# Hough sums of a vision kernel in three chunks of ten angles instead of four chunks of row residues

## The chip, the cores and the metric

One Trainium2 chip; the program runs on its 8 cores, each of which computes what all images need and writes the output of its own image. The metric is the device time of the slowest core in microseconds.

## What is computed

The batch is 8 images x of 128 channels, 32 x 32 pixels, all in float32. Cut to what matters:

```python
y = conv1x1(x, W_to)                                   # 128 -> 32 channels
total = maximum(vote.sum(axis=0), 1)                   # vote: 1024 pixels x (89 rho rows * 30 angles), 0 or 1
ht = einsum('bcp,pq->bcq', relu(y), vote) / total      # Hough sums
z = relu(batchnorm(conv over 9 rho rows(ht)))          # statistics over the whole batch
iht = einsum('bcq,pq->bcp', relu(z), vote) / 32        # back to the image
h2 = conv3x3(concat(y, iht))                           # 64 -> 32 channels
x1 = batchnorm(x + conv1x1(h2, W_from))                # 32 -> 128 channels
out = haar bands of x1, fused, gated by a spatial and a channel map, projected, back to pixels
```

The votes are a fixed pattern for which the program is laid out; it looks at the votes that it was given in every run, and has a slow path behind a flag for others.

## The kernel before

**Votes and chunks.** Pixels stand in 8 groups of 128 (16 rows by 8 columns of the image each). Rho rows are taken in 12 blocks of 4 (RB = 4); block number and residue t name a row. Since the pixels of a group meet only some blocks, each pair of chunk and group keeps a range of blocks (KEPT, line 53). The chunks (NCH) are the four residues; chunk c, group k keeps b - a blocks of 30 angles each. The kept columns are one array, votec, loaded in half chunks (load_votes, line 404) into raw, and rounded into ring by ScalarE or VectorE (ROUND_ACT and ROUND_DVE, lines 142 and 143). What is not kept is the rest, loaded in 15 pieces and only looked at for values outside the pattern (the looks); look(c), line 1071, looks at the kept votes.

**Products.** The images are two groups g of 4 images x 32 channels. relu(y) is transposed (transposes_r) and split into a high and a low part, rT. hough(g, t), line 540, sums 2 parts x 8 pixel groups = 16 products into one bank, at columns a * 30 to b * 30. vote_totals, line 572, sums the votes themselves with 32 small products after all Hough sums of group 0. Each bank is copied to ht by ScalarE (t = 0, 2) or VectorE (t = 1, 3) (ht_act, ht_dve). spread(g), line 560, moves channels so that the residue becomes part of the partition; ht_norm divides by total; ht4_hi and ht4_lo split; rho_conv(b), line 583, does the convolution over rho for one image of each partition quarter in 9 products.

**The way back.** Normalized z is transposed (transposes, line 662; each waits for zT_lo of two before), split by ScalarE (zT_hi) and VectorE (zT_lo), and back(g, n, banks), line 674, multiplies with the transposed votes, tiles_first and tiles_later, which VectorE rounds (round_tiles) between the zT_lo. tiles_later take ring's place and are issued once all Hough sums are done.

**Order.** Each engine has one hand-written list with semaphores. SP issues nearly all loads on one queue: wto, image 0, vec, images 1 to 3, votes, w_rho, images 4 to 7, w3, wfrom, then, once votes are rounded and looked at, tiles_first and pieces. TensorE's list for this stretch is at lines 614 to 641: group 0's projection, transposes, four Hough chunks, totals, spread, rho products 0 and 1, projection of group 1, rho 2, transposes, rho 3, group 1's four chunks, spread, rho 4 to 7. keep_clock (line 526) issues products whose result nobody reads (fillers); WARM_SPREAD and WARM_L1 (line 114) say how many stand after each spread and in the gate part of the tail.

## Time and profile before

| | us |
|---|---|
| median of 3 runs | 133.38 (132.99 to 135.2) |
| profiled execution, device time | 131.97 |
| its span, slowest core | 130.2 |
| TensorE busy | 112.3 (86%) |
| VectorE busy | 64.3 (49%) |
| ScalarE busy | 55.2 (42%) |

The page gives busy time by engine, a picture of the span in 40 slices, DMA queues, the chain that ended last, and groups of instructions. A matmul's duration in it includes its latency, so that neighbours overlap; the spacing of starts is what a product costs in a row of them. A float32 product that is not of the rounded kind (fp32r) shows as two.

### The profile page before, as it was taken

The page shows a single profiled execution, that of the slowest core. Times are in us where ns is not written, and L with a number is a line of the kernel's source. Part 1 is how long each engine was busy: PE and PEld are TensorE (multiplying, and loading weights), DVE is VectorE, ACT ScalarE, POOL GpSimd, SP SyncE. Part 2 cuts the span into 40 slices and gives each one's busy share as a digit, 9 for nine tenths or more (in the row PEclk, how much of TensorE's full clock was granted, in tenths as well). Part 3 has the DMA queues.
Part 4 walks back from the last instruction along what each step waited for, and adds up shares of the span by engine and source line. Part 5 has one row for each costly group of instructions (what it writes and reads, how often), then busy time and mean ns, then how long its engine had stood idle before and what let it go on. Part 6 is the DMA issues. An engine that isn't in the chain of part 4 may idle for free.

```text
span 130.2 us, 2813 instructions; the slowest of 8 cores (128.8 to 130.2 us)
## 1 busy us (share of the span) xinstructions
PE 112.3 (86%) x1177; PEld 78.0 (60%) x1177; DVE 64.3 (49%) x146; ACT 55.2 (42%) x101; POOL 18.4 (14%) x47
## 2 busy tenths in 40 slices
PE   6669997979999979989999999999978798897700
PEld 4212596749599949735588868856633235684500
DVE  0033776498653065859993700050027997323480
ACT  0040656525561124357992420091022998732500
POOL 7400000000000000000000000001039100391390
PEclk9999999999999999999999999999999999999995
DMA  4799999999999999999999991000000000000004
GB/s 25 205 335 267 301 315 268 366 348 215 210 201 193 381 374 203 211 206 225 343 399 351 295 316 43 5 0 5 5 0 0 5 0 0 0 0 0 5 8 166
DMA packets 6485, 22.12 MB, mean 170 GB/s; under 512 B 1109, under 2 KB 1501, under 8 KB 6109
## 3 DMA queue, kind: packets, MB, share of 16 engines
q1 hardware_dynamic: 6325, 21.77, 58.3%
q8 instruction: 11, 0.18, 0.6%
q10 hardware_dynamic: 144, 0.13, 0.3%
q14 instruction: 5, 0.04, 0.1%
HBM read 21.37 MB, written 0.52 MB: 168 GB/s over the span
## 4 chain that ended last, share of the span: by engine, by line
PE 55%; DMA 11%; DVE 9%; issue 7%; ACT 6%; SPq 5%; POOL 3%; POOLq 1%; DVEq 0%
PE psum L684 14%; PE psum L608 13%; DMA raw<-votec 11%; PE psum L597 7%; PE psum L555 7%; SPq L407 3%; ACT devs L983 3%; PE psum L529 3%; PE psum L670 2%; PE psum L754 2%; PE psum L520 1%; PE psum L769 1%; SPq L411 1%; DVE zst L1138 1%; POOL lifted L373 1%
## 5 line engine op out<-in xcount | busy, mean ns | idle before, releaser
L555 PE MATMUL psum<-ring,rT 128*128 128x180 f32 (+4 forms) x128 | 16.0, 280 | 1.1 <-ACT ring L848 1.0
L555 PEld LDWEIGHTS psum<-ring,rT 128*128 128x128 f32 x128 | 15.1, 191 | 1.9 <-issue 1.5
L597 PE MATMUL psum<-ht,w_rho_r 128*128 128x360 f32 (+1 forms) x72 | 13.1, 334 | 0.8 <-ACT ht L848 0.7
L597 PEld LDWEIGHTS psum<-ht,w_rho_r 128*128 128x128 f32 x72 | 11.9, 188 | 2.4 <-issue 2.0
L529 PE MATMUL psum<-rT 128*128 128x512 f32 x37 | 11.5, 426 | 1.5 <-DVE X L1268 1.4
L492 POOL PARTITION_ALL_REDUCE inexact<-rest x1 | 0.6, 564 | 83.8 <-ACT image_piece L880 83.8
L684 PE MATMUL psum<-tiles_later,zT 120*128 120x512 f32 (+2 forms) x64 | 11.6, 336 | 0.0
L684 PEld LDWEIGHTS psum<-tiles_later,zT 120*128 120x128 f32 x64 | 9.8, 189 | 1.4
L608 PE MATMUL psum<-pad,w 32*32 32x512 f32 x288 | 10.5, 599 | 0.0
L983 ACT ACTIVATE devs<-X,small 128x1024 f32<-128x1024 f32 x8 | 9.2, 1151 | 2.3 <-DVE small L1273 2.3
L520 PE MATMUL psum<-X,wto 128*32 128x512 f32 x32 | 8.4, 597 | 2.0 <-DMA X<-x 2.0
L608 PE MATMUL psum<-pad_i,w 32*32 32x512 f32 x288 | 10.1, 596 | 0.0
L1268 DVE SCALAR_TENSOR_TENSOR X<-psum,vec,X 128x1024 f32<-128x1024 f32 x8 | 9.8, 1279 | 0.6 <-PE psum L738 0.6
L529 PEld LDWEIGHTS psum<-rT 128*128 128x128 f32 x37 | 6.4, 189 | 6.1 <-DVE X L1268 4.5
L529 PE MATMUL psum<-ones 128*128 128x256 f32 (+1 forms) x20 | 7.8, 531 | 1.0 <-POOL ones L466 1.0
L608 PEld LDWEIGHTS psum<-pad_i,w 32*32 32x32 f32 x288 | 6.5, 103 | 3.1 <-issue 0.3
L684 PE MATMUL psum<-tiles_first,zT 120*128 120x512 f32 x32 | 7.9, 398 | 0.0
L684 PEld LDWEIGHTS psum<-tiles_first,zT 120*128 120x128 f32 x32 | 5.8, 188 | 2.9 <-ACT zT L848 0.8
L848 ACT ACTIVATE ring<-raw 128x720 fp32r<-128x720 f32 (+3 forms) x5 | 4.1, 814 | 7.8 <-DMA raw<-votec 7.8
L880 ACT ACTIVATE image_piece<-image_piece 128x1040 f32<-128x1040 f32 x7 | 7.4, 1060 | 0.0
L848 ACT ACTIVATE ht<-htm 128x360 fp32r<-128x360 f32 x8 | 3.9, 501 | 7.8 <-DVE htm L1128 7.8
L908 ACT ACTIVATE z<-psum,vec 128x420 f32<-128x420 f32 x8 | 4.9, 612 | 5.2 <-PE psum L597 3.7
(166 smaller groups left out, 152.3 us busy)
## 6 DMA issues: line engine op xcount, KB each, us to landing
image_piece<-rest SPq DMA_DIRECT2D x9, 520.0 KB, 13.1
X<-x SPq DMA_DIRECT2D x8, 512.0 KB, 12.6
back_piece<-rest SPq DMA_DIRECT2D x4, 520.0 KB, 12.1
tiles_first_in<-votet SPq DMA_DIRECT2D x1, 1920.0 KB, 18.8
raw<-votec SPq DMA_DIRECT2D x4, 360.0 KB, 11.1
tiles_later_in<-votet SPq DMA_DIRECT2D x1, 1320.0 KB, 14.1
tiles_later_in<-votet SPq DMA_DIRECT2D x1, 1200.0 KB, 18.4
raw_piece<-rest SPq DMA_DIRECT2D x2, 520.0 KB, 14.9
```

The costliest lines, as they stand in the source:

```text
L407: sp.dma_start(half_of(raw, c, half), ins["votec"][:, a:b]).then_inc(sem(f"votes_in{c}_{half}"), 16)
L520: mm = nc.tensor.matmul(bank[Y_BANKS[h]][CW * j:CW * j + CW, :], wto[:, :], X[:, J * g + j, 512 * h:512 * h + 512], start=True, stop=True, ...
L529: nc.tensor.matmul(o, weights, data, start=True, stop=True)
L555: mm = nc.tensor.matmul(bank[HOUGH_BANKS[g][t]][:, a * NTH:b * NTH], rT[:, l, k, g, :], votes_of(ring, t, k), start=(k == 0 and l == 0), s ...
L597: mm = nc.tensor.matmul(o[:, c0:c0 + n], w_rho_r[:, wl, s, :], ht4[:, hl, b, ZSEG - n:ZSEG], start=first, stop=(s == 2 and hl == 1))
L608: mm = nc.tensor.matmul(bank[4 + j][CW * q:CW * q + CW, :], w3[CW * j:CW * j + CW, part, tap, :], image[CW * j:CW * j + CW, g, HP * h + dy ...
L684: return nc.tensor.matmul(bank[banks + r][:, a * BR * BC:b * BR * BC], zT[0:WROWS, g, n, l, t, :, :].rearrange("p j c -> p (j c)"), tiles_ ...
L848: return nc.scalar.activation(o, i, ACT.Copy)
L880: nc.scalar.activation(pieces[SLOTS[i]][:, :], pieces[SLOTS[i]][:, :], ACT.Abs, accum_out=rest[:, NCH + n:NCH + n + 1]).then_inc(sem("act_ ...
L908: nc.scalar.activation(z[:, b, :], bank[Z_BANKS[b]][:, 0:ZSEG], ACT.Identity, bias=vec[:, V_BFILT:V_BFILT + 1]).then_inc(sem("z_sb"), 1)
L983: nc.scalar.activation(devs[:, i % 2, :], v_of(i), ACT.Square, bias=small[:, 20:21], accum_out=vsq[:, i:i + 1]).then_inc(sem("vsq"), 1)
L1268: V.scalar_tensor_tensor(v, psum[:, o:o + 2, :], vec[:, V_BFROM:V_BFROM + 1], v, ALU.add, ALU.add, accum_out=vsum[:, i:i + 1]).then_inc(se ...
```

## The change

- The chunks are three thirds of the angles (NCH = 3, TH = 10). A chunk and pixel group keep one range of blocks for all four residues, and one product writes all four: four runs in the bank, 120 columns apart. A group has 3 x 16 Hough products in place of 4 x 16.
- votec and the rest are laid out anew. The tiles of the way back keep their old sets.
- vote_totals(u) is per chunk: 32 products each, written in runs of 10 columns with stride 30. For group 0 the order is Hough 0, totals 0, Hough 1, totals 1, totals 2, Hough 2.
- ScalarE rounds each first half, VectorE each second; rT_lo(0), looks and copies on VectorE are reordered around them. VectorE copies one chunk of sums (u = 1), ScalarE two. ScalarE rounds the rho weights before it copies Hough sum 2, no longer after.
- wto and vec are issued from ScalarE's queue ahead of everything there, no longer from SP's.
- Fillers: after the first spread 2 instead of 3; in the gate part 1 instead of 2 and 2 instead of 4.

```diff
@@ -45,7 +45,8 @@
 SEG = NBLK * NTH
 NOUT = NBLK + 2
 ZSEG = NOUT * NTH
-NCH = RB
+NCH = 3
+TH = NTH // NCH
 BR, BC = 16, 8
 NR, NC = HH // BR, WW // BC
 
...
@@ -54,10 +55,10 @@
     angle = np.arange(NTH) * (np.pi / 2 / NTH)
     i, j = np.meshgrid(np.arange(HH), np.arange(WW), indexing="ij")
     rho = (j[:, :, None] - (WW - 1) / 2) * np.cos(angle) + ((HH - 1) / 2 - i[:, :, None]) * np.sin(angle)
-    row = np.round(rho).astype(int).reshape(NR, BR, NC, BC, NTH).transpose(0, 2, 1, 3, 4).reshape(KP, -1) + REACH
+    row = np.round(rho).astype(int).reshape(NR, BR, NC, BC, NTH).transpose(0, 2, 1, 3, 4).reshape(KP, -1, NTH) + REACH
     kept = []
-    for t in range(RB):
-        met = [r[r % RB == t] // RB for r in row]
+    for u in range(NCH):
+        met = [r[:, TH * u:TH * u + TH] // RB for r in row]
         span = [[int(m.min()), int(m.max()) + 1] for m in met]
 
         span[int(np.argmin([a for a, _ in span]))][0] = 0
...
@@ -70,12 +71,12 @@
 
 CHOFF, KOFF = [], []
 _o = 0
-for _t in range(RB):
+for _u in range(NCH):
     CHOFF.append(_o)
     KOFF.append([])
-    for _a, _b in KEPT[_t]:
+    for _a, _b in KEPT[_u]:
         KOFF[-1].append(_o)
-        _o += (_b - _a) * NTH
+        _o += (_b - _a) * RB * TH
 CHOFF.append(_o)
 KH = KP // 2
 NREST = KP * NQ - CHOFF[-1]
...
@@ -111,7 +127,7 @@
 assert all(met_columns(*TILES[0], r) == (0, NC) for r in range(NR))
 
 TOTCOLS = -(-SEG // 32) * 32
-WARM_START, WARM_RT, WARM_SPREAD, WARM_V, WARM_NORM, WARM_L1 = 4, 1, (3, 2), 3, 11, (1, 1, 3, 2, 4)
+WARM_START, WARM_RT, WARM_SPREAD, WARM_V, WARM_NORM, WARM_L1 = 4, 1, (2, 2), 3, 11, (1, 1, 3, 1, 2)
 CUT_ROWS = 12
 
 CUT_NORM = NPIX // 2
...
@@ -119,7 +135,8 @@
 FUSED_BANKS, SUM_BANKS = (0, 6), (3, 5)
 
 Y_BANKS, RT_BANKS = (0, 1), (4, 5, 2, 3)
-HOUGH_BANKS = ((2, 3, 4, 5), (4, 5, 0, 1))
+HOUGH_BANKS = ((2, 3, 4), (4, 5, 0))
+SPREAD_BANKS = ((2, 3, 4, 5), (4, 5, 0, 1))
 TOTAL_BANK, ZAGG_BANK = 6, 0
 Z_BANKS = (7, 6, 7, 6, 6, 7, 2, 3)
 
...
@@ -139,8 +156,8 @@
 
 NORMALIZE = ((2,), (3, 4, 5), (), (), (), ())
 
-ROUND_ACT = ((0, 0), (2, 0), (2, 1), (3, 0), (3, 1))
-ROUND_DVE = ((0, 1), (1, 0), (1, 1))
+ROUND_ACT = ((0, 0), (1, 0), (2, 0))
+ROUND_DVE = ((0, 1), (1, 1), (2, 1))
 
 Y_FIRST, Y_STATS, Y_LAST, Y_BACK = 1, (1, 1), 1, (2, 1, 1)
 
...
@@ -406,11 +428,8 @@
                 b = CHOFF[c + 1] if half else KOFF[c][KH]
                 sp.dma_start(half_of(raw, c, half), ins["votec"][:, a:b]).then_inc(sem(f"votes_in{c}_{half}"), 16)
 
-            sp.dma_start(wto[:, :], ins["wto_t"]).then_inc(sem("wto_in"), 16)
             for b in range(J):
                 sp.dma_start(X[:, b, :], ins["x"][b]).then_inc(sem(f"x_in{b}"), 16)
-                if b == 0:
-                    sp.dma_start(vec[:, :], ins["vecs"]).then_inc(sem("vec_in"), 16)
             for c in range(NCH):
                 for half in range(2):
                     load_votes(c, half)
...
@@ -537,22 +556,24 @@
                     if k % 4 == 3:
                         mm.then_inc(sem("rT_ps"), 1)
 
-            def hough(g, t):
-
-                if g and t == 0:
+            def hough(g, u):
+
+                if g and u == 0:
                     pe.wait_ge(sem("ht_norm"), J)
-                if g and t == 2:
+                if g and u == 2:
                     pe.wait_ge(sem("y_sb"), 4)
+                out_ = bank[HOUGH_BANKS[g][u]][:, 0:RB * NBLK * TH].rearrange("p (t q) -> p t q", t=RB)
                 for l in range(2):
-                    if l or t >= 2:
+                    if l or u == 2:
                         pe.wait_ge(sem("rT_lo"), 2 * g + 2)
                     for k in range(KP):
                         if l == 0 and k % KH == 0:
                             pe.wait_ge(sem("rT_hi"), 2 * g + 1 + k // KH)
                         if g == 0 and l == 0 and k % KH == 0:
-                            wait_rounded(pe, t, k // KH)
-                        a, b = KEPT[t][k]
-                        mm = nc.tensor.matmul(bank[HOUGH_BANKS[g][t]][:, a * NTH:b * NTH], rT[:, l, k, g, :], votes_of(ring, t, k),
+                            wait_rounded(pe, u, k // KH)
+                        a, b = KEPT[u][k]
+                        mm = nc.tensor.matmul(out_[:, :, a * TH:b * TH], rT[:, l, k, g, :],
+                                              votes_of(ring, u, k).rearrange("p (t q) -> p t q", t=RB),
                                               start=(k == 0 and l == 0), stop=(k == KP - 1 and l == 1),
                                               skip_group_check=True)
                 mm.then_inc(sem("hough_ps"), 1)
...
@@ -561,23 +582,27 @@
 
 
                 pe.wait_ge(sem("ht_act"), 2 * g + 2)
-                pe.wait_ge(sem("ht_dve"), 2 * g + 2)
+                pe.wait_ge(sem("ht_dve"), g + 1)
                 for j in range(J):
                     for t in range(RB):
-                        mm = nc.tensor.matmul(bank[HOUGH_BANKS[g][j]][CW * t:CW * t + CW, 0:SEG],
-                                              ident[CW * j:CW * j + CW, CW * j:CW * j + CW], ht[CW * j:CW * j + CW, t, :],
+                        mm = nc.tensor.matmul(bank[SPREAD_BANKS[g][j]][CW * t:CW * t + CW, 0:SEG],
+                                              ident[CW * j:CW * j + CW, CW * j:CW * j + CW], ht[CW * j:CW * j + CW, t, :, :],
                                               start=True, stop=True, tile_position=(CW * j, CW * t), skip_group_check=True)
                     mm.then_inc(sem("spread_ps"), 1)
 
-            def vote_totals():
+            def vote_totals(u):
 
                 pe.wait_ge(sem("consts"), 1)
+                for half in range(2):
+                    wait_rounded(pe, u, half)
                 for k in range(KP):
-                    for c in range(NCH):
-                        a, b = KEPT[c][k]
-                        mm = nc.tensor.matmul(bank[TOTAL_BANK][CW * c:CW * c + CW, a * NTH:b * NTH], ones_half[:, :],
-                                              votes_of(ring, c, k).bitcast(BF16)[:, 1::2], start=(k == 0), stop=(k == KP - 1),
-                                              tile_position=(0, CW * c), skip_group_check=True)
+                    a, b = KEPT[u][k]
+                    n = (b - a) * TH
+                    for t in range(RB):
+                        mm = nc.tensor.matmul(by_third(bank[TOTAL_BANK][CW * t:CW * t + CW, 0:SEG], u)[:, a:b, :],
+                                              ones_half[:, :], votes_of(ring, u, k)[:, n * t:n * t + n].bitcast(BF16)[:, 1::2],
+                                              start=(u == 0 and k == 0), stop=(u == NCH - 1 and k == KP - 1),
+                                              tile_position=(0, CW * t), skip_group_check=True)
                 mm.then_inc(sem("total_ps"), 1)
 
             def rho_conv(b):
...
@@ -619,9 +644,12 @@
             transposes_r(0)
             warm_ones = lambda n: keep_clock(n, bank[7][:, 0:256], ones[:, :], ones[:, 0:1].to_broadcast([128, 256]))
             warm_ones(WARM_RT)
-            for t in range(RB):
-                hough(0, t)
-            vote_totals()
+            hough(0, 0)
+            vote_totals(0)
+            hough(0, 1)
+            vote_totals(1)
+            vote_totals(2)
+            hough(0, 2)
             spread(0)
             warm_ones(WARM_SPREAD[0])
             pe.wait_ge(sem("w_rho_r"), 2)
...
@@ -847,6 +875,8 @@
             def copy(o, i):
                 return nc.scalar.activation(o, i, ACT.Copy)
 
+            act.dma_start(wto[:, :], ins["wto_t"]).then_inc(sem("wto_in"), 16)
+            act.dma_start(vec[:, :], ins["vecs"]).then_inc(sem("vec_in"), 16)
             act.wait_ge(sem("vec_in"), 16)
 
             act.wait_ge(sem("l1_var"), 2)
...
@@ -889,9 +919,10 @@
                 act.wait_ge(sem("r_done"), i + 1)
                 to_pad(i, "y_sb", func=ACT.Identity, bias=vec[:, V_BTO:V_BTO + 1])
 
-            def ht_act(g, t):
-                act.wait_ge(sem("hough_ps"), RB * g + t + 1)
-                copy(ht[:, t, :], bank[HOUGH_BANKS[g][t]][:, 0:SEG]).then_inc(sem("ht_act"), 1)
+            def ht_act(g, u):
+                act.wait_ge(sem("hough_ps"), NCH * g + u + 1)
+                copy(ht[:, :, :, TH * u:TH * u + TH], hough_of(g, u)) \
+                    .then_inc(sem("ht_act"), 1)
 
             def ht4_hi(b):
                 act.wait_ge(sem("ht_norm"), b + 1)
...
@@ -915,11 +946,10 @@
             y_to_pad(1)
             round_votes(*ROUND_ACT[1])
             ht_act(0, 0)
-            for c, half in ROUND_ACT[2:]:
-                round_votes(c, half)
-            ht_act(0, 2)
+            round_votes(*ROUND_ACT[2])
             act.wait_ge(sem("w_rho_in"), 16)
             copy(w_rho_r[:, 0, :, :], w_rho[:, :, :]).then_inc(sem("w_rho_r"), 1)
+            ht_act(0, 2)
             for b in range(3):
                 ht4_hi(b)
             z_out(0)
...
@@ -1156,21 +1188,20 @@
 
             relu_y(0)
             relu_y(1)
+            rT_lo(0)
             round_votes(*ROUND_DVE[0])
-            rT_lo(0)
             rT_lo(1)
-            for c, half in ROUND_DVE[1:]:
-                round_votes(c, half)
             look(0)
+            round_votes(*ROUND_DVE[1])
+            look(1)
             ht_dve(0, 1)
-            for c in range(1, NCH):
-                look(c)
-            ht_dve(0, 3)
+            round_votes(*ROUND_DVE[2])
+            look(2)
             dve.wait_ge(sem("w_rho_r"), 1)
             V.tensor_tensor(w_rho_r[:, 1, :, :], w_rho[:, :, :], w_rho_r[:, 0, :, :].bitcast(F32),
                             ALU.subtract).then_inc(sem("w_rho_r"), 1)
             dve.wait_ge(sem("consts"), 1)
-            dve.wait_ge(sem("total_ps"), 1)
+            dve.wait_ge(sem("total_ps"), NCH)
             link(V.transpose(totalT[:, :], bank[TOTAL_BANK][:, 0:TOTCOLS]))
             link(V.tensor_scalar(tot_col[:, :], totalT[:, ::32], 1.0, None, ALU.max))
             link(V.reciprocal(tot_col[:, :], tot_col[:, :]))
```

## Rows read from the trace of the kernel before

**Rows 1.** The page: span, granted clock and DMA activity in 40 slices of 3.25 us.

```profile
span 130.2 us, 2813 instructions; the slowest of 8 cores (128.8 to 130.2 us)
PEclk9999999999999999999999999999999999999995
DMA  4799999999999999999999991000000000000004
```

**Rows 2.** The chain of waits in order of time: start us, us, what.

```profile
3.52 0.74 SPq L407
...
8.29 14.58 DMA raw<-votec
...
22.89 0.79 ACT ring L848
...
23.82 1.59 PE psum L555 x12
...
28.04 0.55 DVE htm L1128
...
29.26 3.25 PE psum L597 x18
...
38.45 7.18 PE psum L555 x64
...
71.12 0.88 PE psum L670 x8
```

**Rows 3.** Timeline of SP's first issues: start us, duration us, queue, line.

```profile
0.73 0.38 SPq L409 DMA_DIRECT2D wto<-wto_t  x1
...
1.16 0.42 SPq L411 DMA_DIRECT2D X<-x  x1
```

**Rows 4.** DMA issues, window 3.5 to 4.28: count, KB, us from issue to landing.

```profile
raw<-votec SPq DMA_DIRECT2D x1, 360.0 KB, 10.4
```

**Rows 5.** Timeline of the early path, single operations: start, duration, engine, line, shape.

```profile
15.23 0.54 DVE L1117 CAST ring<-raw 128x720 fp32r<-128x720 f32 x1 [0.44 <-DMA raw<-votec]
...
19.66 0.45 ACT L848 ACTIVATE ht<-psum 128x360 f32<-128x360 f32 x1
...
22.96 0.93 DVE L1077 SCALAR_TENSOR_TENSOR z<-raw 128x735 uint16<-128x735 uint16 x1 [0.74 <-DMA raw<-votec]
...
25.33 0.86 PE L578 MATMUL psum<-ring,ones_half 128*32 128x240 bf16 x32
...
25.88 0.55 DVE L1170 TENSOR_TENSOR w_rho_r<-w_rho,w_rho_r 128x384 fp32r<-128x384 f32 x1
```

**Rows 6.** Timeline of TensorE's products back to the image, second group.

```profile
75.69 3.93 PE L684 MATMUL psum<-tiles_first,zT 120*128 120x512 f32 x16
...
79.46 5.61 PE L684 MATMUL psum<-tiles_later,zT 120*128 120x128 f32 x32
```

**Rows 7.** Timeline from the second group's spread to its rho products.

```profile
46.33 0.90 PE L567 MATMUL psum<-ht,ident 32*32 32x360 f32 x32 [0.72 <-DVE ht L1124]
...
47.20 0.97 DVE L1128 TENSOR_TENSOR htm<-psum,total 128x360 f32<-128x360 f32 x2 [1.01 <-PE psum L567]
...
48.32 6.28 PE L597 MATMUL psum<-ht,w_rho_r 128*128 128x420 f32 x36
```

**Rows 8.** Timeline of VectorE around the last tiles of the transposed votes.

```profile
64.48 1.50 DVE L1143 CAST tiles_later<-tiles_later_in 120x2560 fp32r<-120x2560 f32 x1 [0.18 <-DMA tiles_later_in<-votet]
...
68.58 1.29 DVE L1233 TENSOR_TENSOR zT<-psum,zT 120x512 fp32r<-120x512 f32 x2 [0.27 <-ACT zT L848]
```

**Rows 9.** Timeline of the gate products near the end.

```profile
118.90 0.14 ACT L1006 ACTIVATE hid<-psum 8x1 f32<-8x1 f32 x1
...
119.39 0.60 PE L779 MATMUL psum<-hid,w2t 8*128 8x1 f32 x4
...
120.23 0.35 DVE L1309 TENSOR_SCALAR chout<-spat,chm 128x256 f32<-128x256 f32 x1 [1.69 <-ACT chm L1008]
...
120.96 1.89 PE L784 MATMUL psum<-chout,proj 128*128 128x256 f32 x8
```

More of the change, by code:

```diff
@@ L92, with met_blocks @@
 TILES = [(w, t) for w in WORDER for t in range(RB)]
+def met_blocks():
+    angle = np.arange(NTH) * (np.pi / 2 / NTH)
+    i, j = np.meshgrid(np.arange(HH), np.arange(WW), indexing="ij")
+    rho = (j[:, :, None] - (WW - 1) / 2) * np.cos(angle) + ((HH - 1) / 2 - i[:, :, None]) * np.sin(angle)
+    row = np.round(rho).astype(int).reshape(NR, BR, NC, BC, NTH).transpose(0, 2, 1, 3, 4).reshape(KP, -1) + REACH
+    spans = []
+    for t in range(RB):
+        met = [r[r % RB == t] // RB for r in row]
+        spans.append([(int(m.min()), int(m.max()) + 1) for m in met])
+    return spans
+MET = met_blocks()
 def met_columns(w, t, r):
-    met = [q for q in range(NC) if KEPT[t][NC * r + q][0] < WBLK * (w + 1) and KEPT[t][NC * r + q][1] > WBLK * w]
+    met = [q for q in range(NC) if MET[t][NC * r + q][0] < WBLK * (w + 1) and MET[t][NC * r + q][1] > WBLK * w]
     return (met[0], met[-1] + 1) if met else (0, 0)
@@ L214, in hough_haar_program @@
         raw = at("raw", [128, CHOFF[-1]], F32, r_raw)
-        assert WINOFF[1] + PIECE <= CHOFF[-1] and NTILE - WINOFF[1] <= CHOFF[-1]
         tile_bufs = []
@@ L634, in _ @@
             rho_conv(3)
-            for t in range(RB):
-                hough(1, t)
+            for u in range(NCH):
+                hough(1, u)
             spread(1)
@@ L1195, in _ @@
             ht_dve(1, 1)
-            ht_dve(1, 3)
             ht_norm(J)
```

39 lines of the change are left out of this document (24 added, 15 removed).

## Prediction

> **What bounds the kernel now.** I read the page first: its span, its row of the granted clock and its row of DMA activity [rows 1]. The clock row is at its top tenth until the last slice, so TensorE ran at 2.4 GHz throughout; the DMA row is at 9 from the third slice to the 24th, that is from 6.5 to 78 us. Nearly all loading is one unbroken stream on SP's queue. Two things therefore set time early: the stream, until the votes are there, and TensorE behind it.
>
> Then the chain of waits in order of time [rows 2]. It is DMA until the last half chunk of votes lands (8.29 + 14.58 = 22.87 us), then ScalarE rounds it, TensorE does the last Hough products, and through copies, totals, spread and division the chain reaches the rho products at 29.26. From there it is mostly TensorE: 64 Hough products of the second group take 7.18 us, and the transposes of L670 stand in it too, ready to run as soon as TensorE is. Last I read the issues at the start [rows 3], one issue with its landing [rows 4], and the timeline in five places: single operations of the early path [rows 5], the products back to the image [rows 6], the way from spread to rho products [rows 7], and where a faster TensorE would meet the stream [rows 8] and the fillers [rows 9].
>
> **Columns.** Working KEPT out by both versions: before, the four chunks hold 1440, 1470, 1470 and 1470 columns (5850); after, the three hold 1520, 1760 and 1960 (5240). Votes shrink by 610 columns x 512 B = 0.312 MB, from 2.995 to 2.683 MB. A piece of the rest grows from 1040 to 1080 columns, 0.020 MB each; 15 pieces give back all that the votes save. The tile columns for the way back do not change.
>
> **A. The votes land earlier.** The first image is issued at 1.16 us, behind wto at 0.73 [rows 3]. With wto and vec on ACT's queue it can go at 0.73: 0.43 us. This step issues two DMAs on ACT's queue, ahead of ACT's own wait for vec; ACT has nothing else to do until vec is there, vec is wanted only by small norms, and wto must be there only when the first image is. Bound from below: nothing, if the stream does not start sooner. The rate: the first half chunk lands at 3.52 + 10.4 = 13.92, the last at 22.87 [rows 2, 4]; the seven between carry 2.995 - 0.369 = 2.626 MB in 8.95 us, 293 GB/s. So 0.312 MB are worth 1.06 us. The last votes land at 22.87 - 0.43 - 1.06 = 21.4 us.
>
> **B. From the last votes to the rho products.** Before: 29.26 - 22.87 = 6.39 us [rows 2]. After, the last half chunk (960 columns) is rounded on VectorE. A cast of 720 columns takes 0.54 [rows 5], so 0.72; hop 0.14 (23.68 to 23.82 [rows 2]). Then totals of chunk 2, 32 matmuls: 32 took 0.86 with about four times the columns each [rows 5]; bounds 0.2 (columns alone) and 0.86 (count alone), I take 0.7, nearer the count. The totals' wait is new: it asks for both halves of chunk 2, and all 16 products of that chunk are queued behind it, where before only 12 ran after the last rounding [rows 2]. Then these 16 Hough products, 1.95 (16 at 112 ns and a bit for the wide ones, part C), a copy on ScalarE of 480 columns at 0.45 per 360 [rows 5], 0.60, hop 0.14. From the spread's first matmul to the first division 47.20 - 46.33 = 0.87 and on to the rho products 48.32 - 47.20 = 1.12 [rows 7]. Sum 0.72 + 0.14 + 0.7 + 1.95 + 0.6 + 0.14 + 0.87 + 1.12 = 6.24, some 0.15 less than before. The division also needs the totals' chain: VectorE looks at 980 pairs (0.93 for 735 [rows 5], so 1.24), subtracts w_rho and runs the four small steps, 28.04 - 25.88 = 2.2 us before [rows 2, 5]; that ends 0.72 + 1.24 + 2.2 = 4.2 after landing, under the spread's 0.72 + 0.14 + 0.7 + 1.95 + 0.6 + 0.14 + 0.87 = 5.1. So VectorE's totals, the end of the path before, are covered; they come into view only if they slip by 0.9 us. The earlier totals (0 and 1) lie in TensorE's wait for votes. Filler three is dropped in a gap that waits anyway: nothing. The copy of chunk 1 now stands ahead of the last rounding on VectorE; by my landings (20.4 for chunk 1's products, 21.1 for the copy's end) it is 0.3 us clear of the votes.
>
> **C. The Hough products of the second group.** Nothing waits for DMA there. Its 64 products take 7.18 us [rows 2], 112 ns each, for 183 columns on average. Wide products: 16 of 512 columns in 79.46 - 75.69 = 3.77 us, 236 ns [rows 6], 0.46 ns a column. 183 columns at that rate would be 85 ns, so the 112 look like a floor per weight load. The 32 products after them agree: 16 of 512 leave 5.61 - 3.77 = 1.84 us for 16 of 128 and 256 columns, 115 ns [rows 6]. After: 48 products, most at 160 to 240 columns and so at the floor (112 ns), six of 280 at 129: 48 x 112 + 6 x 17 = 5.5 us against 7.18, **1.65 us** saved. Bound: if time went by columns alone, 10,480 / 11,700 x 7.18 = 6.43, only 0.75 saved.
>
> By the Trainium skill ("TensorE: Matmul & The Clock Gate", LDWEIGHTS) a load takes its columns over 1.2 GHz whatever its rows, which as an estimate is 107 ns for 128; the row's 112 agrees, and by the page alone the 48 products would be some 5.1 us.
>
> **D. The stream meets the faster TensorE.** By now TensorE is 0.43 + 1.06 + 0.15 + 1.65 = 3.3 us ahead. The last tiles are ahead by less: in a stream without gaps a landing moves only with the start and the bytes before it, 0.43 + (0.312 - 6 x 0.020) / 0.293 = 1.1 us. Before, they landed at 64.48 (VectorE waited 0.18 us for them); their cast, two looks and then zT_lo(2) follow, with 0.27 us to spare at 68.58 [rows 8]. Each look covers 1080 columns instead of 1040; at the 0.93 us for 735 of [rows 5] that is 0.05 us each, 0.1 together. After: VectorE is free at 68.31 - 1.1 + 0.1 = 67.3, zT_lo(2) ends at 68.0, plus hop 68.1; the transposes want to start at 71.12 - 3.3 = 67.8 [rows 2]. With a little more at zT_lo(3), I take **0.5 us lost**. Bounds: 0, if the stream gains 1.6; 1.6, if it gains nothing (0.5 + 1.1).
>
> **E. Fewer fillers at the tail.** hid is written at 118.90 + 0.14 = 119.04; with a hop of 0.14 the product could start at 119.18, it starts at 119.39 behind two fillers: 0.2. chout ends at 120.58 and its products start at 120.96 behind four fillers: with the hop, 0.25 [rows 9]. Sum 0.45 us; nothing else waits for them.
>
> **Sum.** 0.43 + 1.06 + 0.15 + 1.65 - 0.5 + 0.45 = 3.24, so 3.2 us. The profiled execution took 131.97 with a span of 130.2; it would be 128.8 with a span of 127.0. The three timed runs have their median at 133.38, 1.4 above the profiled one; taken off that, **130.2 us**.
>
> **Rivals.**
> *The stream holds it (tiles late).* If the start does not move and the rate drops, the landings stay and D costs 1.6, A loses 0.43: gain 1.7, 131.7 us. For it: the gapless DMA row [rows 1]. Against: the bytes do shrink before the tiles.
> *Products cost by columns.* C gives 0.75, so the sum is 0.9 worse, 131.1 us; TensorE then reaches the tiles 0.9 later and D's 0.5 shrinks, 130.6 at best; I put it at 130.9. Against it: 115 ns for the narrow ones in [rows 6].
> *The clock falls.* With fewer fillers, TensorE pauses longer between the gate products, and the four last pairs of products run at 1.2 GHz: their 1.89 us [rows 9] double on a path of which ScalarE covers part; about 1.2 us: 131.4 us. For it: the stretch is a string of short products that each wait for another engine [rows 9]. Against: the clock never moved before the last slice [rows 1].
> *Scattered sums (the other side).* Each Hough product now writes its bank in four pieces, 120 columns apart, and each total in runs of ten. No row shows a product that writes with gaps. If such writes run at half speed, 0.92 ns a column instead of 0.46, a product of 218 columns costs 201 ns: 48 x 201 = 9.6 us instead of 5.5, and 16 on the early path 16 x (245 x 0.92) = 3.6 instead of 1.95. That is 5.8 us worse, 0.5 returned by D: 130.2 + 5.3 = 135.5 us. It decides from (3.2 + 0.5) / 64 = 58 ns more per product. The Trainium skill ("PSUM — Partial Sum Buffer", Specifications) says that any non-contiguous access slows matmuls significantly; by that rule this rival holds, though the pieces here are 40 to 70 columns long.
>
> **Chances.** Forecast 0.55 (its own range 129.2 to 130.9); stream 0.13; columns 0.12; clock 0.09; scattered 0.07, half of it over 2% slower; less or nothing from the start, by itself, 0.04. The 80% range reaches from all extras (D nothing, totals 0.2, a little more from the stream) at 129.0 to 132.2, past the stream case with another 0.5 for the clock. A measurement here tells some 2% (2.67 us, so 130.71) from no change. Faster 0.56: the forecast but for its upper end, and the better half of the columns case. Slower: about half of the scattered case, 0.04. Same: the other 0.40.
>
> **What would show it.** The last votes' rounding starts at about 21.4 us; the first rho product of group 0 at 27.6; 48 products in about 5.5 us after the second transposes; a wait of VectorE for tiles_later of over 1 us, and a short stall of the transposes at 68; the clock row at 9 to the end. Products of 160 to 240 columns above 130 ns would make C wrong; rounding after 22 would make A wrong.

## The result, and the profile after

The changed kernel takes 135.78 us (median of 10 runs, 134.11 to 136.69), the kernel before 133.47 (median of 10 on the same chips): ratio 1.0148, 95% interval 1.009 to 1.0205. It is 1.5% slower, where I had forecast 130.2 us. Here and below, a ratio leaves out the executions that took over 1.5% longer than the kernel's fastest or had one die slow, and a median keeps them, so the two can differ by some tenths of a per cent. The profiled execution took 135.41, with spans from 130.2 to 133.5 us; the slowest core is core 7.

The page of the changed kernel, the three rows that answer to [rows 1]; a slice is 3.34 us here:

```profile
span 133.5 us, 2857 instructions; the slowest of 8 cores (130.2 to 133.5 us)
PEclk9999999999999999998559999999999999999586
DMA  2899999999999999999999492000000000000004
```

The clock row is new: two slices at 5 in the middle (from 63.4 us on) and one near the end. Nothing of that kind stood in [rows 1].

The chain of waits of the changed kernel in order of time (start us, us, what), against [rows 2]:

```profile
22.16 2.10 PE psum L575 x16
...
27.18 3.29 PE psum L622 x18
...
36.42 5.49 PE psum L575 x48
...
44.56 3.30 PE psum L622 x18
...
57.57 2.21 PE psum L633 x57
59.79 3.08 issue
62.86 1.93 PE psum L633 x7
64.79 6.10 PE psum L712 x16
70.90 0.88 PE psum L698 x8
```

The rho products of the first group begin at 27.18 (29.26 before), the second group's 48 Hough products take 5.49 us (64 took 7.18), and its rho products begin at 44.56 (48.32 in [rows 7]). Until here all came as forecast: TensorE is 3.76 us ahead, slowest core against slowest core. Then L633, the step of the 3x3 convolution ahead of back(0,0), breaks off after 57 of 64 products; 3.08 us of "issue" follow, time in which the engine waited for nothing that the profile shows; seven products, then 16 at half clock. The same stretch of the kernel before, on its core 7 (timeline: start, us, engine, line):

```profile
61.02 2.35 PE L608 MATMUL psum<-pad,w 32*32 32x512 f32 x64
63.30 3.95 PE L684 MATMUL psum<-tiles_first,zT 120*128 120x512 f32 x16
67.08 1.04 PE L670 MATMUL psum<-ident,z 128*120 128x128 f32 x8
```

From the step's first product to the transposes it was 67.08 - 61.02 = 6.1 us; now 70.73 - 57.50 = 13.2 by the same view. Of the 7.2 us lost, 3.1 are the standstill, 2.2 the 16 products (6.0 instead of 3.8 us), and most of the rest the seven products (1.9 us, where 7/64 of 2.35 would be 0.26). This one place turns a lead of 3.5 us into a lag of 3.65, and the core ends 3.7 us after its counterpart (133.5 against 129.8). All eight cores show the gap, 2.8 to 4.1 us from the 57th product's start to the 58th's.

Where TensorE was when it stopped: counting each weight load, product and semaphore record of TensorE as one, the gap comes after exactly 1211 of them on every core. (Records are counted from 0, so that record 1211 is the first behind the gap.) Queue q8, whose kind is "instruction", carried 11 packets of 16 KB in this execution, and one of them ends shortly before TensorE goes on. Two windows of the DMA view of core 7, 54 to 59.5 us and 59.5 to 61.5 us (queue, kind: packets, MB, share of the engines' time):

```profile
q1 hardware_dynamic: 167, 1.19, 96.9%
q14 instruction: 1, 0.01, 0.6%
...
q1 hardware_dynamic: 107, 0.43, 97.0%
q8 instruction: 1, 0.02, 4.3%
```

No packet of q8 begins in the 5.5 us ahead of the gap, and one in it, while the loading stream on q1 holds 97% of the 16 engines. 256 records before the stop, at record 955, TensorE was at 54.14 us. So the packet began 5.7 us after that record, and TensorE went on 1.6 us after the packet was in.

### The profile page after: what moved, and what is told of

Same layout as the page of the kernel before. It is cut to its first block, busy times and chain, and to the rows that moved or that the text cites. A ratio compares the mean times of both kernels' runs of the same rounds, so it can differ in the third digit from the quotient of the medians.

```text
span 133.5 us, 2857 instructions; the slowest of 8 cores (130.2 to 133.5 us)
## 1 busy us (share of the span) xinstructions
PE 114.2 (85%) x1204; PEld 76.7 (57%) x1204; DVE 63.4 (47%) x142; ACT 55.1 (41%) x99; POOL 18.4 (14%) x47
## 4 chain that ended last, share of the span: by engine, by line
PE 63%; issue 9%; DVE 8%; ACT 7%; DMA 7%; POOL 3%; SPq 1%; POOLq 1%; DVEq 0%
PE psum L712 16%; PE psum L633 14%; PE psum L575 8%; PE psum L622 7%; DMA X<-x 7%; PE psum L539 4%; ACT devs L1013 3%; PE psum L698 2%; PE psum L548 2%; ACT ht L876 2%; PE psum L782 2%; PE psum L588 1%; PE psum L797 1%; POOL lifted L395 1%; PE psum L554 1%
## 5 line engine op out<-in xcount | busy, mean ns | idle before, releaser
L633 PE MATMUL psum<-pad,w 32*32 32x512 f32 x288 | 12.3, 610 | 3.1 <-issue 3.1
L575 PE MATMUL psum<-ring,rT 128*128 128x200 f32 (+3 forms) x96 | 12.3, 282 | 0.3 <-DVE ring L1148 0.3
L548 PE MATMUL psum<-rT 128*128 128x512 f32 x34 | 10.8, 428 | 1.5 <-DVE X L1298 1.4
L575 PEld LDWEIGHTS psum<-ring,rT 128*128 128x128 f32 x96 | 11.5, 190 | 0.6 <-ACT rT L876 0.4
L712 PE MATMUL psum<-tiles_first,zT 120*128 120x512 f32 x32 | 10.2, 482 | 0.0
L633 PE MATMUL psum<-pad_i,w 32*32 32x512 f32 x288 | 10.1, 596 | 0.0
L712 PEld LDWEIGHTS psum<-tiles_first,zT 120*128 120x128 f32 x32 | 7.5, 241 | 4.3 <-issue 2.5
L548 PEld LDWEIGHTS psum<-rT 128*128 128x128 f32 x34 | 5.9, 189 | 6.0 <-DVE X L1298 4.5
L633 PEld LDWEIGHTS psum<-pad_i,w 32*32 32x32 f32 x288 | 6.5, 103 | 3.1 <-issue 0.3
L910 ACT ACTIVATE image_piece<-image_piece 128x1080 f32<-128x1080 f32 x7 | 7.6, 1092 | 0.0
L876 ACT ACTIVATE zT<-psum 120x512 fp32r<-120x512 f32 x6 | 3.4, 595 | 10.0 <-PE psum L698 10.0
L633 PEld LDWEIGHTS psum<-pad,w 32*32 32x32 f32 x288 | 3.3, 103 | 6.4 <-issue 6.0
```

The costliest lines, as they stand in the source:

```text
L548: nc.tensor.matmul(o, weights, data, start=True, stop=True)
L575: mm = nc.tensor.matmul(out_[:, :, a * TH:b * TH], rT[:, l, k, g, :], votes_of(ring, u, k).rearrange("p (t q) -> p t q", t=RB), start=(k = ...
L633: mm = nc.tensor.matmul(bank[4 + j][CW * q:CW * q + CW, :], w3[CW * j:CW * j + CW, part, tap, :], image[CW * j:CW * j + CW, g, HP * h + dy ...
L712: return nc.tensor.matmul(bank[banks + r][:, a * BR * BC:b * BR * BC], zT[0:WROWS, g, n, l, t, :, :].rearrange("p j c -> p (j c)"), tiles_ ...
L876: return nc.scalar.activation(o, i, ACT.Copy)
L910: nc.scalar.activation(pieces[SLOTS[i]][:, :], pieces[SLOTS[i]][:, :], ACT.Abs, accum_out=rest[:, NCH + n:NCH + n + 1]).then_inc(sem("act_ ...
```

## Experiments

Theory 1, put up before the runs: TensorE's instructions come in blocks of 256; a block's transfer is asked for near the start of the one ahead, and has to get through the same DMA engines as the loading stream. The change adds 60 records ahead of back(0,0) (two for each product: 64 more for the totals, 32 fewer for the Hough sums of both groups, two fewer for a filler), which moves the border from the transposes behind 16 slow products into products of 36 ns, and TensorE is early as well. The Trainium skill ("Runtime: NRT & Kernel Launch", Instruction fetch mechanics) says that a sequencer fetches blocks of 16 KiB, 256 instructions, over a DMA queue of its own, and calls the crossing mostly hidden; the first agrees with the 16 KB packets and the 256 records, the second held for the kernel before and not here. Theory 2: the last tiles, the cause that I had forecast, set the loss.

**e2, the kernel before with more records of TensorE.**

```diff
             warm_ones(WARM_RT)
+            keep_clock(15, bank[7][:, 0:8], ones[:, :], ones[:, 0:1].to_broadcast([128, 8]))
```

> The kernel before the change with 15 products of 8 columns added after the first transposes, while TensorE waits for votes; their results are not used. They are 60 more records of TensorE and nothing else. Theory 1 (instructions late): record 1211 moves from the transposes behind back(0,0) to the 57th of 64 products of the convolution, where the changed kernel stalls; TensorE gets there some 5.4 us after record 955 instead of 9.4. A stall of 2 to 3.5 us there with no waiting instruction, probably half clock after it: 136 to 139 us against 133.4. Every theory that lays the loss on the Hough sums, the fillers or the tiles: nothing changes (within 0.5 us), since the 15 products lie in a wait of over 5 us.

Measured: 143.88 us, ratio 1.0833 (1.0701 to 1.0964). Far too much, and for a reason that I had not allowed for: the place was not a wait. TensorE had been busy with filler and Hough products there, the 30 narrow products and the filler's two took 3.85 us, and the granted clock fell to half at 18 to 21 us for 13.7 to 17.1 us. The gap at record 1211 was there as well, 1.5 to 2.3 us, but the 11 us can't be laid on it. The edit had to be placed anew.

**e2b, the same 60 records in a place that waits.**

```diff
-WARM_START, WARM_RT, WARM_SPREAD, WARM_V, WARM_NORM, WARM_L1 = 4, 1, (3, 2), 3, 11, (1, 1, 3, 2, 4)
+WARM_START, WARM_RT, WARM_SPREAD, WARM_V, WARM_NORM, WARM_L1 = 4, 1, (2, 2), 3, 11, (1, 1, 3, 2, 4)
...
+            keep_clock(16, bank[7][0:32, 0:8], ones[:, 0:32], ones[:, 0:1].to_broadcast([128, 8]))
             warm_ones(WARM_SPREAD[0])
```

> The kernel before the change, with one of the three fillers behind the first spread replaced by 16 products of 8 columns with 32 columns of weights (64 records for the filler's 4, so 60 more, as in e2; together some 0.85 us for the filler's 0.52, in front of a wait of 0.74 us). Unlike e2 the narrow products do not stand in the busy stretch of the votes, where they took 3.85 us and the clock fell at 19 us. Theory 1 (instructions late): record 1211 is again the 57th product of 64 of the convolution at about 62 us, and TensorE stops there 2 to 3 us with nothing to wait for: 135 to 138 us, against 133. Theories that blame the Hough sums, the fillers of the tail or the tiles: 133, within 0.6.

Measured: 138.34 us, ratio 1.0441 (1.0285 to 1.0597). Timeline of its core 7:

```profile
60.86 2.28 PE L608 MATMUL psum<-pad,w 32*32 32x512 f32 x57
64.50 1.06 PE L608 MATMUL psum<-pad,w 32*32 32x512 f32 x7 [1.35 <-issue]
65.48 5.53 PE L685 MATMUL psum<-tiles_first,zT 120*128 120x512 f32 x16
```

The kernel before, with its own Hough sums, queue and tail, now stops after the same 57th product, on all eight cores (1.7 to 3.1 us from start to start), and six of them ran at half clock after it. On one core the clock also fell at 23.7 us, behind the added products, so not all of the 4.4% belongs to the gap. What the gap costs by itself shows on core 0, which kept the full clock: it came to the step 1.2 us later than in the kernel before and, behind a gap of 3.06 us from start to start, stayed 4.7 us later through the tail. The gap needs nothing of the change except the number of records.

**e1, one convolution step from ahead of back(0,0) to behind back(0,2).**

```diff
-Y_BACK = (2, 1, 1)
+Y_BACK = (1, 2, 1)
```

> The changed kernel, but with one step of the 3x3 convolution (16 calls, 64 records of TensorE) moved from ahead of back(0,0) to behind back(0,2). Theory 1, TensorE's instructions come late: in the changed kernel TensorE stands still for 3.08 us after the 57th product of these steps, at its 1211th record on every core, and its own instruction transfer (queue q8) ends only 1.6 us before it goes on. With the step moved, record 1211 lies behind back(0,0), some 4 us of slow products later, so the stall goes, and with it the 6.8 us at half clock: back(0,1) starts near 64 instead of 71.5, the transposes after it wait for VectorE until about 69.3 (74.4 before), and the moved step gives 1.2 us back: 135.8 - 3.9 = 131.9 us, 131 to 133.5. Theory 2, the last tiles set the loss (landed at 64.56 as before): the transposes can't start earlier whatever stands ahead of them, and the moved step comes on top: 135.8 to 137.

Measured: 133.84, 131.28, 133.93 and 136.32 us, beside 132.6 (median) for the kernel before. The median, 133.9, is above the range that I gave. The gap at record 1211 is gone on all eight cores. But the cores now part: 125.7 to 132.0 us in one execution. Six of the eight stood idle for 1.6 to 4.2 us for zT_lo at the transposes (1,1), on four of them followed by half clock; the two cores without that wait ended at 126.5 and 125.7.

**e4, the step between back(0,1) and those transposes.**

```diff
-Y_BACK = (2, 1, 1)
+Y_BACK = (1, 1, 1, 1)
...
             back(0, 1, 0)
+            conv_y(Y_BACK[3])
             transposes(1, 1)
```

> As e1_conv_later, but the convolution step goes between back(0,1) and the transposes behind it, where theory 1 sees TensorE waiting for VectorE. Theory 1: no stall, and the step is hidden: 130.5 to 132 us. Theory 2: as e1 or as the changed kernel, 135 to 137.

Measured: 133.34, 133.54, 129.13 and 133.53 us, one run below my range and three above it. The gap at record 1211 is gone here too. The time of a run is its slowest core's, and in three of the four runs two to four cores lay 3 to 6 us behind the rest. Two cores of one execution, timelines of TensorE, first core 0 (span 125.5 us), then core 7 (131.5 us), and VectorE of core 7:

```profile
58.28 3.99 PE L712 MATMUL psum<-tiles_first,zT 120*128 120x512 f32 x16
62.11 1.04 PE L698 MATMUL psum<-ident,z 128*120 128x128 f32 x8
...
66.92 1.09 PE L698 MATMUL psum<-ident,z 128*120 128x128 f32 x8
```

```profile
57.93 3.99 PE L712 MATMUL psum<-tiles_first,zT 120*128 120x512 f32 x16
61.76 1.04 PE L698 MATMUL psum<-ident,z 128*120 128x128 f32 x8
...
70.71 1.93 PE L698 MATMUL psum<-ident,z 128*120 128x128 f32 x8 [4.08 <-DVE zT L1264]
```

```profile
64.47 1.49 DVE L1176 CAST tiles_later<-tiles_later_in 120x2560 fp32r<-120x2560 f32 x1 [3.43 <-DMA tiles_later_in<-votet]
...
68.67 1.28 DVE L1186 SCALAR_TENSOR_TENSOR back_piece<-back_piece,back_piece 128x1080 uint32<-128x1080 uint32 x1 [1.51 <-DMA back_piece<-rest]
```

VectorE's cast of the last tiles began at 61.14 on core 0 and at 64.47, after a wait of 3.43 us, on core 7; two looks follow it there, the second after a wait of 1.51 us for its own piece, and only then zT_lo. So behind the first wait stands the place that I had forecast, with the late tiles ahead of two looks. It costs what it lasts, and half clock for 6.8 us from 68.5 us on.

**e5, the tiles earlier and nothing else.**

```diff
             load_piece(4)
-            load_piece(5)
...
             load_tiles(2)
+            load_piece(5)
```

> The changed kernel with one piece of the votes' rest (0.553 MB) loaded behind the last tiles instead of ahead of them. The tiles land some 1.9 us earlier (62.7 instead of 64.6). Theory 1: TensorE's stall and the half clock after it stay, and they, not the tiles, set the end: 135.8, within 0.5. Theory 2 (tiles late): 1.5 to 1.9 us faster, near 134.

Measured: 135.06 us, ratio 1.0209 (1.0081 to 1.0338). Core 0, VectorE's cast and TensorE:

```profile
60.46 1.49 DVE L1175 CAST tiles_later<-tiles_later_in 120x2560 fp32r<-120x2560 f32 x1
```

```profile
57.46 2.28 PE L633 MATMUL psum<-pad,w 32*32 32x512 f32 x57
62.25 1.93 PE L633 MATMUL psum<-pad,w 32*32 32x512 f32 x7 [2.50 <-issue]
64.10 6.16 PE L712 MATMUL psum<-tiles_first,zT 120*128 120x512 f32 x16
```

The cast starts at 60.1 to 62.7 us on the eight cores instead of 60.8 to 65.1, and the time is near that of the changed kernel (135.78), not the 134 of theory 2. Theory 2 alone falls: as long as TensorE stops at record 1211, nothing shows that it waits for the tiles.

**e7, both edits together.** The diffs of e4 and e5.

> Both edits on the changed kernel: the convolution step behind back(0,1), as e4, and one piece of the rest (0.553 MB) loaded behind the last tiles, as e5. Theory 1 with the tiles as a second wait behind the stall: in e4 the stall at record 1211 was gone on all cores, but on the cores where the last tiles landed near 64.5 TensorE waited 2 to 4 us for VectorE and ran at half clock after it; with the tiles at 60.5 on all cores, as in e5, every core should end like the good ones of e4 (125.5 to 127): 129 to 130 us. If the instructions' transfer were not the cause in e4, or the tiles not its second wait: 132 to 134.

Measured: 130.16, 129.34, 135.23 and 135.11 us. Two of the four lie 5 us above my range. In the profiled execution all cores end within 125.1 to 128.3 us; three still stood idle for 1.3 to 2.0 us at the transposes (1,1). Core 3, VectorE and then TensorE:

```profile
62.69 1.49 DVE L1176 CAST tiles_later<-tiles_later_in 120x2560 fp32r<-120x2560 f32 x1 [2.88 <-DMA tiles_later_in<-votet]
64.10 1.28 DVE L1186 SCALAR_TENSOR_TENSOR raw_piece<-raw_piece,image_piece 128x1080 uint32<-128x1080 uint32 x1
...
66.50 1.28 DVE L1186 SCALAR_TENSOR_TENSOR back_piece<-back_piece,back_piece 128x1080 uint32<-128x1080 uint32 x1 [1.12 <-DMA back_piece<-rest]
...
67.71 1.28 DVE L1264 TENSOR_TENSOR zT<-psum,zT 120x512 fp32r<-120x512 f32 x2
```

```profile
68.55 1.22 PE L698 MATMUL psum<-ident,z 128*120 128x128 f32 x8 [2.02 <-DVE zT L1264]
```

Between the cast and zT lie two looks, each with its own piece to wait for. They are no part of the way back.

**e10, the looks behind the differences.**

```diff
-BACK_LOOKS = (1, 1, 1)
+BACK_LOOKS = (1, 1, 3)
-DVE_BACK_LOOKS = (1, 1, 5)
+DVE_BACK_LOOKS = (3, 3, 5)
```

on top of e7.

> e7 with VectorE's two looks and one of ScalarE's moved behind the casts and differences of the transposes after the last tiles. In e7 three cores still waited 1.8 to 2.5 us at the transposes (1,1), and on the timeline VectorE stood in the looks (2.6 us, and 1.1 us of waiting for a piece) between the cast of the last tiles and zT_lo(2). Theory: the tiles' second wait is these looks; without them the transposes find zT_lo by 66 us, no core waits over 1 us there, and all cores end within 125.5 to 127: 129 to 129.8 us. Rival, the tiles' landing alone: the wait stays on the cores where they land after 62.5, and nothing changes against e7.

Measured: 129.52 us, ratio 0.9719 (0.9618 to 0.982); no run above 130.3. Its page:

```profile
span 127.6 us, 2857 instructions; the slowest of 8 cores (125.4 to 127.6 us)
PEclk9999999999999999999999999999999999999596
```

Its core 2, VectorE and TensorE:

```profile
64.39 1.49 DVE L1176 CAST tiles_later<-tiles_later_in 120x2560 fp32r<-120x2560 f32 x1 [3.63 <-DMA tiles_later_in<-votet]
65.80 1.28 DVE L1264 TENSOR_TENSOR zT<-psum,zT 120x512 fp32r<-120x512 f32 x2
```

```profile
68.38 1.09 PE L698 MATMUL psum<-ident,z 128*120 128x128 f32 x8
```

No core waits over 1 us at record 1211 or at the transposes, the middle of the clock row is whole again, and seven of eight cores end within 125.4 to 126.1 us. On core 2 the last tiles' cast began at 64.39, as late as in e4's core 7, and the transposes (1,1) found zT ready all the same: with such a landing it is the looks behind it that make the wait. This is the fastest of the versions tried.

**e11, TensorE's program untouched, the stream moved away.** The last tiles are loaded straight behind the first, all 15 pieces after the second transposes, the looks after the way back.

```diff
             load_tiles(0)
-            for i in range(4):
-                load_piece(i)
-            sp.wait_ge(sem("rT_ps"), 4)
-            load_piece(4)
-            load_piece(5)
             sp.wait_ge(sem("hough_ps"), G * NCH)
             load_tiles(1)
             load_tiles(2)
             sp.wait_ge(sem("z_ps"), B)
-            for i in range(6, NPIECE):
+            sp.wait_ge(sem("zT_ps"), 2)
+            for i in range(NPIECE):
                 load_piece(i)
...
-LOOKS_STATS = 1
+LOOKS_STATS = 0
-BACK_LOOKS = (1, 1, 1)
+BACK_LOOKS = (3, 4, 5)
-DVE_BACK_LOOKS = (1, 1, 5)
+DVE_BACK_LOOKS = (5, 5, 5)
```

> The changed kernel with TensorE's instructions, their order and their number untouched, and only the loading stream rearranged: the two last tile loads come straight behind the first tiles, and all 15 pieces of the rest are issued only after the second transposes on the way back (about 57 us); the looks at them move behind the way back. The queues are then empty when TensorE crosses its 955th record at 54 us. Theory 1 (the instructions' transfer is late because it queues behind the stream: it started at 59.9, 5.8 us after that record, where without a stream it starts 0.5 us after): the transfer starts before 55, the stall at record 1211 goes, and the tiles are there too, so back(0,1) follows the transposes without a wait: span 126 to 127.5, 129.5 to 131 us if the later looks are hidden. If the stall comes from the place or the kind of the instructions (the convolution, its banks, a branch), it stays where it was: 135 to 136.

Measured: 131.81 us, ratio 0.9838 (0.9727 to 0.995). Core 7, the DMA view's activity row over the span, its queues from 54 to 56.3 us, and TensorE's timeline:

```profile
DMA  4999999999810799916999999996000000000004
...
q1 hardware_dynamic: 22, 0.07, 13.9%
q8 instruction: 1, 0.02, 3.7%
```

```profile
56.84 2.35 PE L627 MATMUL psum<-pad,w 32*32 32x512 f32 x64
59.12 3.98 PE L706 MATMUL psum<-tiles_first,zT 120*128 120x512 f32 x16
...
89.44 4.43 PE L627 MATMUL psum<-pad_i,w 32*32 32x512 f32 x124 [1.04 <-issue]
```

With the same instructions in the same order, the 64 products run through on every core, because the packet comes early: it begins 1.1 us after record 955 on this core, 1.3 in the median of eight, against 5.6 in the changed kernel. What was moved shows up again: the DMA row now reaches to 89 us, and all eight cores stop before record 1979, for 1.0 to 2.5 us, three blocks of 256 further on, in the next run of short products; TensorE goes on 1.3 to 1.6 us after that block's packet is in. The stop follows the stream, and e11, 0.8 us above its range, stays 2.3 us behind e10.

**e12, e11 with the convolution step of e4.**

> e11 and the convolution step behind back(0,1) together. By theory 1 either edit removes the stall, so the second adds little: within 0.7 us of e11, 129 to 130.5 us, and no core with a wait of over 1 us between 57 and 75 us. If e11 keeps the stall, this one loses it as e4 did and lands near 130.

Measured: 131.3 us, ratio 0.9831 (0.9719 to 0.9943): the second edit adds nothing to e11, and no core waits over 1 us between 57 and 75 us. It stays 0.8 us above the range that I gave; all eight cores stop ahead of record 1979 here too, for 1.2 to 2.6 us, which neither expectation had.

**e8, the fillers of the kernel before on e7.**

```diff
-WARM_START, WARM_RT, WARM_SPREAD, WARM_V, WARM_NORM, WARM_L1 = 4, 1, (2, 2), 3, 11, (1, 1, 3, 1, 2)
+WARM_START, WARM_RT, WARM_SPREAD, WARM_V, WARM_NORM, WARM_L1 = 4, 1, (3, 2), 3, 11, (1, 1, 3, 2, 4)
```

> e7 with the fillers of the kernel before (3 behind the spread, and 2 and 4 instead of 1 and 2 at the tail). If my step E holds, the dropped fillers are worth 0.45 us and this is slower by that: 129.5 to 130.5. If the fillers held the clock in the tail (in the changed kernel five of eight cores fell to half clock from about 123 us for 3.4 us before the end), this is up to 0.6 us faster than e7.

Measured: 130.1 to 135.5 us in ten runs, spread like e7's (median 133.7, above my range), so the total doesn't tell half a microsecond; the tail alone does. Timelines from the gates' products to the bands' products (L797 to L812 in the changed kernel, L798 to L813 in e8), first core 0 and core 3 of the changed kernel, then core 3 of e8:

```profile
118.13 1.89 PE L797 MATMUL psum<-sa,maps 128*128 128x256 f32 x8
...
123.23 1.99 PE L812 MATMUL psum<-chout,proj 128*128 128x256 f32 x8
```

```profile
118.77 1.89 PE L797 MATMUL psum<-sa,maps 128*128 128x256 f32 x8
...
123.87 3.39 PE L812 MATMUL psum<-chout,proj 128*128 128x256 f32 x8
```

```profile
111.67 1.89 PE L798 MATMUL psum<-sa,maps 128*128 128x256 f32 x8
...
117.33 1.89 PE L813 MATMUL psum<-chout,proj 128*128 128x256 f32 x8
```

From first product to first product: 5.10 us with the fewer fillers, 5.66 with the old ones, and so on all cores of the kernels (5.64 to 5.66 in the kernel before). So dropping them gains 0.54 us. But on five of the changed kernel's cores, core 3 among them, the clock falls within 0.7 us of the bands' first product, these eight take up to 3.6 instead of 2.0 us, and from them to the end it is 9.3 to 9.6 us instead of 9.0 to 9.2. That didn't happen on any core with the old fillers; it did on one core of e7 and on core 2 of e10, which is that execution's slowest.

**e9, e7's edits on the kernel before.**

> The two edits of e7 on the kernel before the change: a convolution step behind back(0,1), a piece behind the last tiles. There TensorE came to the transposes at 67.1 and to back(0,1) at 71.5 without a wait for instructions or tiles, so nothing is to be won: theory 1 gives 133.0, within 0.7, so that e7 against e9 shows what the Hough sums, the queue and the fillers are worth by themselves, some 3.2 us. If the edits win for a reason of their own (less work at that place), e9 gains as much as e7 does, 4 to 6 us.

Measured: 132.58 us, ratio 0.9987 (0.9907 to 1.0068). The edits win nothing where there is no stop and no wait for tiles. Against this kernel e10's 129.52 is 3.1 us faster, though e10 has the looks' edit besides and ran on another chip: about what the change brings once nothing takes it back.

**The block's transfer over all runs.** From the trace's records, medians of the eight cores, us: TensorE's record 955, the q8 packet's start and end, the record ahead of the border (1210), the one behind it (1211), and how long after the packet's end that came (least and most of the cores).

```
kernel         955    packet          1210   1211    behind the packet
before       57.96  63.16 - 64.23   67.27  67.38   2.55 to 3.95
after        54.05  59.79 - 61.20   59.10  62.62   1.29 to 1.66
e2b          58.07  63.17 - 64.23   63.13  65.65   1.24 to 1.55
e5           53.86  59.43 - 60.63   58.92  62.01   1.36 to 1.49
e4           53.83  59.53 - 60.82   62.75  62.86   1.55 to 2.09
e10          53.90  59.77 - 61.04   62.82  62.93   1.36 to 2.63
e11          54.83  55.83 - 57.16   59.79  59.80   1.27 to 2.94
```

In the three kernels of the table that stop, TensorE goes on 1.2 to 1.7 us after the packet, on all 24 cores; in no kernel does it pass the border sooner than 1.2 us after it. In the kernels under the full stream the packet starts 4.3 to 6.9 us after record 955, lasts 1.0 to 1.6, and the 1.3 come on top: some 8 us per 256 records. What sets a packet off isn't shown. At most borders it starts behind the record (in the changed kernel 0.2 to 0.7 us behind records 1723 and 1979, where the stream is over), but near record 1467 the changed kernel's starts 21 to 31 records ahead of it. The kernel before took 67.27 - 57.96 = 9.3 us for this block, the changed kernel needed 59.10 - 54.05 = 5.1.

## Why the prediction was wrong, by its own steps

**A held.** The first image is issued at 0.73 us. The last votes, forecast to land at 21.4, land at 20.37 on core 7, and their rounding starts at 20.93. The landing gained more than forecast: in the mean of the eight cores it is 20.5 us, where the kernel before had 22.3, so 1.9 us for the 1.49 of the terms. The 0.56 us between landing and rounding go to the copy of chunk 1, ahead of it on VectorE at 20.36: I had it 0.3 us clear of the votes, and the votes came early. TensorE's first wait is now for wto (0.83 us), which the queue's move put at stake; it cost nothing that shows at 20.9. TensorE and VectorE of the changed kernel, core 7:

```profile
6.48 2.76 PE L539 MATMUL psum<-X,wto 128*32 128x512 f32 x6 [0.83 <-DMA wto<-wto_t]
```

```profile
20.93 0.65 DVE L1148 CAST ring<-raw 128x960 fp32r<-128x960 f32 x1
```

**B held as a sum, in part by luck.** From that rounding to the rho products I worked out 6.24 us; it is 27.18 - 20.93 = 6.25. The totals took 0.43 us (I took 0.7 between 0.2 and 0.86), the 16 Hough products 2.16 (1.95): two errors that nearly cancel.

**C held.** 48 products in 5.49 us, forecast 5.5. The rival of scattered sums fell with it: 114 ns a product although each writes its bank in four runs, where that rival needed 58 ns more. At runs of 40 to 70 columns the rule that stands with it, of the Trainium skill ("PSUM — Partial Sum Buffer", Specifications), doesn't show in this trace. The rival of columns, 6.43 us, fell too.

**D failed, and it decides the result.** The step priced the meeting of TensorE's lead with the stream at 0.5 us, at most 1.6, all of it from one transfer, the last tiles. Two things in it were wrong. The first: the stream carries another transfer that TensorE can't do without, its own instructions, and before the change it came 1.3 to 2.7 us sooner than it was needed (2.55 to 3.95 in the table, less the 1.24 us below which no core went on), so that it stands in none of [rows 1 to 9]. The table above puts it in the prediction's own terms: 8 us needed per block against 5.1 taken. With the half clock behind it, this cost 7.2 us on the slowest core. I had a rival for a transfer that is late and one for the clock, but each at another place and for a quarter of this price at most. The second: I priced the last tiles as one short wait, the same on every core. In the mean they do land earlier, at 63.5 us where the kernel before has 64.4 (I took 1.1 us), but at 60.8 to 65.0 us on the eight cores, and the time is that of the slowest core. e4 shows the wait behind them at 4.08 us on one core and 1.97 on another, and at 0.7 or less on the other six; the bound of 1.6 was too narrow. Part of that wait is none of the tiles': I had counted the two looks as work alone, and one of them waited 1.1 to 1.5 us for its own piece (e7, e4).

**E held in size, and its rival came true with it.** 0.54 us gained (forecast 0.45), and some 0.4 given back (9.50 - 9.07 in the mean) on five of eight cores by the clock, which my rival had put at 1.2 us with a chance of 0.09.

**The sum.** Without D's loss the terms give 0.43 + 1.06 + 0.15 + 1.65 + 0.45 = 3.7 us; e10 is 133.53 - 129.52 = 4.0 us below the kernel before (2.4 to 5.1 by the interval of its ratio), and 3.1 below e9. The traces say it more closely: on core 7 TensorE reaches the convolution ahead of back(0,0) 61.02 - 57.50 = 3.5 us earlier, where the terms give 3.3, and E gave 0.54 for 0.45. So the savings were sized well; what was missed is what they ran into. In the list of what would show the forecast stood "the clock row at 9 to the end", and that is the line that broke.

## What to carry to other kernels

When a change makes TensorE's early work faster or adds many short products, don't only ask which data are late next, but when its next block of instructions comes: count its records in blocks of 256, see in the trace how long after a border the instruction queue's packet starts (here, over all kernels, 0.1 to 1.3 us behind records 1723 and 1979 where the stream is over, 4 to 7 behind record 955 under the full stream), and see whether a block of short products now falls into the saturated stretch. A gap named "issue" in the chain, after the same number of records on all cores, is what it looked like here. The cure here was order, not less work: slow products (236 ns) into the block under the stream, the 36 ns ones where TensorE waits anyway, and checks that nobody waits for behind the operations that somebody does.

## What the runs showed of the hardware

- An instruction packet that is late stops TensorE with no semaphore named: 2.8 to 4.1 us on all cores of the changed kernel. The stop moved with the records (e2b) and with the stream (e11, record 1979), and TensorE went on 1.2 to 1.7 us after the packet's end each time.
- A standstill is dear beyond its length. After the stop at record 1211 the granted clock was at half for 3.4 or 6.8 us on all eight cores of the changed kernel, and on core 7 the 16 products behind it took 6.0 instead of 3.8 us. The length of the gap alone doesn't tell whether it falls: in e2b it fell behind a gap of 1.9 us from start to start (core 7), in e11 on one of the four cores with gaps of 2.1 to 2.5 us ahead of record 1979.
- The clock fell without a stop of TensorE as well: with 15 products of 8 columns (30 in the trace, as each shows as two) put into a stretch that had been full of wide ones (e2), the granted clock fell to 1.2 GHz at 18 to 21 us and stayed there for 14 to 17 us. On core 7 the first spread begins at 33.50 us instead of 25.90, which is 7.6 of that kernel's 11 us.
- The landing of one transfer deep in a saturated stream differs by over 4 us between the cores of one execution (the last tiles, 60.8 to 65.0 us), while TensorE's own times agree within 1.3 us up to there (record 955). What hangs on such a landing needs slack for the latest core, as the time is that of the slowest.
